# First turn of layer 0: four staging buffers for the weights, loads in order of use, and the first batch's work between the weights' splits

## The diff under test

Four staging buffers (two in each hidden tile) replace two, each with a semaphore of its own. The loads are issued as context, Wk, x, Wq, Wv, Wo. TensorE no longer waits for everything ahead of turn 0: it waits for the identity at k = 0, for two splits (Wk, Wq) at k = 6, for three and the constants at k = 10, and for the fourth at k = 15. Batch 0's context transpose moves to k = 0, its keys to k = 6, its values to k = 10. The splits move to k = 0, 4, 6 and 8, the constants to k = 2. GpSimd makes the identity first and issues the small constant loads after it.

```diff
-        wstage = [hx[i][:].bitcast(F32).rearrange("p m n -> p (m n)")[:, 0:NK * D] for i in range(2)]
+        wstage = [hx[i // 2][:].bitcast(F32).rearrange("p m n -> p (m n)")[:, i % 2 * NK * D:(i % 2 + 1) * NK * D]
+                  for i in range(4)]
-        s_w = [sem("s_w0"), sem("s_w1")]
+        s_w = [sem(f"s_w{n}") for n in range(4)]
-        STAGED = [(io["L0_xattn_Wk"], wk), (io["L0_xattn_Wv"], wv), (io["L0_xattn_Wq"], wq), (io["L0_xattn_Wo"], wo)]
+        STAGED = [(io["L0_xattn_Wk"], wk), (io["L0_xattn_Wq"], wq), (io["L0_xattn_Wv"], wv), (io["L0_xattn_Wo"], wo)]
+        SPLIT_AT = {0: 1, 4: 2, 6: 3, 8: 4}
+        FIRST_CONTEXT = {0: CX_AT, 6: K_AT, 10: V_AT}
...
         def _(sp):
-            for n, (src, _) in enumerate(STAGED):
-                if n >= 2:
-                    sp.wait_ge(s_wlo, n - 1)
-                sp.dma_start(four(wstage[n % 2]), src.rearrange("(k p) n -> p k n", p=P)).then_inc(s_w[n % 2], 16)
+            def load_weight(n):
+                sp.dma_start(four(wstage[n]), STAGED[n][0].rearrange("(k p) n -> p k n", p=P)).then_inc(s_w[n], 16)
...
                     if c is None:
                         sp.dma_start(cx[0:KEYS, :], io["ctx_1024"][b]).then_inc(ld_c, 16)
+                        load_weight(0)
                     hold(res1, b, 0)
                     sp.dma_start(xin[:], x_v[b]).then_inc(ld_x, 16)
+                    if c is None:
+                        for n in range(1, 4):
+                            load_weight(n)
...
         def _(pool):
             prime(pool, [rstd_done, pen_done, cut_done])
+            nc.gpsimd.memset(ident[:], 0.0).then_inc(s_id0, 1)
+            nc.gpsimd.memset(half[:], -0.5).then_inc(s_id0, 1)
+            pool.wait_ge(s_id0, 2)
+            nc.gpsimd.affine_select(out=ident[:], in_=ident[:], compare_op=ALU.not_equal, fill=1.0, base=0,
+                                    pattern=[[-1, P]], channel_multiplier=1).then_inc(s_ident, 1)
...
         def _(act):
-            act.wait_ge(s_const, 96)
...
-            for n, (_, w) in enumerate(STAGED):
-                act.wait_ge(s_w[n % 2], 16 * (n // 2 + 1))
-                nc.scalar.activation(w[0][:].rearrange("p k n -> p (k n)"), wstage[n % 2], ACT.Copy, scale=WS).then_inc(s_whi, 1)
+            def weight_high(n):
+                act.wait_ge(s_w[n], 16)
+                nc.scalar.activation(STAGED[n][1][0][:].rearrange("p k n -> p (k n)"), wstage[n], ACT.Copy, scale=WS)\
+                    .then_inc(s_whi, 1)
+            def constants():
+                act.wait_ge(s_const, 96)
...
-                if c is None:
-                    for n in (CX_AT, K_AT, V_AT):
-                        context(b, n)
                 for k in range(STATIONS):
+                    if c is None:
+                        if k in SPLIT_AT:
+                            weight_high(SPLIT_AT[k] - 1)
+                        if k in FIRST_CONTEXT:
+                            context(b, FIRST_CONTEXT[k])
+                        if k == 2:
+                            constants()
...
         def _(pe):
-            pe.wait_ge(s_setup, 1)
-            pe.wait_ge(s_bias, 4)
-            pe.wait_ge(s_wlo, len(STAGED))
...
                 for k in range(STATIONS):
+                    if c is None and k in FIRST_CONTEXT:
+                        if k == 0:
+                            pe.wait_ge(s_ident, 1)
+                        elif k == 6:
+                            pe.wait_ge(s_wlo, 2)
+                        else:
+                            pe.wait_ge(s_wlo, 3)
+                            pe.wait_ge(s_bias, 4)
+                            pe.wait_ge(s_setup, 1)
+                        context(b, FIRST_CONTEXT[k])
+                    if c is None and k == 15:
+                        pe.wait_ge(s_wlo, 4)
...
         def _(dve):
...
+            def weight_low(n):
+                w = STAGED[n][1]
                 dve.wait_ge(s_whi, n + 1)
-                vec.scalar_tensor_tensor(w[1][:].rearrange("p k n -> p (k n)"), wstage[n % 2], WS,
+                vec.scalar_tensor_tensor(w[1][:].rearrange("p k n -> p (k n)"), wstage[n], WS,
                                          w[0][:].rearrange("p k n -> p (k n)"), ALU.mult, ALU.subtract).then_inc(s_wlo, 1)
...
                 for k in range(STATIONS):
+                    if c is None:
+                        if k in FIRST_CONTEXT:
+                            context(b, FIRST_CONTEXT[k])
+                        if k in SPLIT_AT:
+                            weight_low(SPLIT_AT[k] - 1)
+                        if k == 2:
+                            constants()
```

More of the change, by code:

```diff
@@ L182, in layer0 @@
         s_const = sem("s_const")
-        s_w = [sem("s_w0"), sem("s_w1")]
+        s_w = [sem(f"s_w{n}") for n in range(4)]
         s_whi = sem("s_whi")
         s_wlo = sem("s_wlo")
-        s_id0 = sem("s_id0")
+        s_id0, s_ident = sem("s_id0"), sem("s_ident")
         s_setup = sem("s_setup")
@@ L293, in _ @@
             pool.dma_start(bk[:], io["L0_xattn_bk"]).then_inc(s_const, 16)
-            nc.gpsimd.memset(ident[:], 0.0).then_inc(s_id0, 1)
             nc.gpsimd.memset(kb[0][:], 0.0).then_inc(s_id0, 1)
             nc.gpsimd.memset(kb[1][:], 0.0).then_inc(s_id0, 1)
-            nc.gpsimd.memset(half[:], -0.5).then_inc(s_id0, 1)
             nc.gpsimd.memset(upper[:], 0.0).then_inc(s_id0, 1)
@@ L304, in _ @@
             pool.wait_ge(s_id0, 9)
[L305 to L308, removed]
+            nc.gpsimd.memset(lower[64:P, :], 1.0).then_inc(s_setup, 1)
+            pool.wait_ge(s_setup, 1)
             def turn(b, c, nxt):
@@ L342, in _ @@
             act.sem_inc(x_out.sem, 1)
-            act.wait_ge(s_const, 96)
[L344 to L347, removed]
-            for n, (_, w) in enumerate(STAGED):
-                act.wait_ge(s_w[n % 2], 16 * (n // 2 + 1))
-                nc.scalar.activation(w[0][:].rearrange("p k n -> p (k n)"), wstage[n % 2], ACT.Copy, scale=WS).then_inc(s_whi, 1)
+            def weight_high(n):
[4 more added lines that the diff above has]
+                act.wait_ge(s_const, 96)
+                nc.scalar.activation(gt[:], gates[:], ACT.Tanh).then_inc(s_tanh, 1)
+                act.wait_ge(s_setup, 1)
+                for q in (0, 64):
+                    nc.scalar.activation(bow[q:q + 1, :], hp[0][q:q + 1, :], ACT.Copy, scale=WS).then_inc(s_tanh, 1)
             def turn(b, c, nxt):
@@ L644, in _, with constants @@
                         res1, res2, w1_lo, w2_lo, h_lo, max_done, b2_lo, dv])
[L645 to L657, removed]
+            def constants():
+                dve.wait_ge(s_const, 96)
+                vec.tensor_scalar(bq[:], bq[:], WS, None, ALU.mult).then_inc(s_bias, 1)
+                vec.tensor_scalar(bk[:], bk[:], WS, None, ALU.mult).then_inc(s_bias, 1)
+                dve.wait_ge(s_tanh, 1)
+                vec.tensor_scalar(gs[:, 0:2], gt[:, 0:2], 1 / WS, None, ALU.mult)
+                vec.tensor_scalar(gs[:, 2:4], gt[:, 2:4], 1 / WS, None, ALU.mult).then_inc(s_bias, 1)
+                dve.wait_ge(s_tanh, 3)
+                dve.wait_ge(s_setup, 1)
+                for q in (0, 64):
+                    ins = vec.scalar_tensor_tensor(bow[q + 32:q + 33, :], hp[0][q:q + 1, :], WS, bow[q:q + 1, :], ALU.mult,
+                                                   ALU.subtract)
+                ins.then_inc(s_bias, 1)
+            def weight_low(n):
+                w = STAGED[n][1]
                 dve.wait_ge(s_whi, n + 1)
-                vec.scalar_tensor_tensor(w[1][:].rearrange("p k n -> p (k n)"), wstage[n % 2], WS,
+                vec.scalar_tensor_tensor(w[1][:].rearrange("p k n -> p (k n)"), wstage[n], WS,
                                          w[0][:].rearrange("p k n -> p (k n)"), ALU.mult, ALU.subtract).then_inc(s_wlo, 1)
-            dve.wait_ge(s_bias, 4)
-            dve.wait_ge(s_setup, 1)
             def turn(b, c, nxt):
@@ L712, in context @@
                         wait(dve, k_ps, d, 1)
+                        if d == 0:
+                            dve.wait_ge(s_bias, 2)
+                            dve.wait_ge(s_setup, 1)
                         vec.tensor_tensor(kf[:], four(bS[:, 0:NG * KEYS]), bk[:].unsqueeze(2).to_broadcast([P, NG, KEYS]), ALU.add)\
```

## The program it belongs to

```python
# layer 0: x and ctx_1024 (8, 120, 512), 16 heads of 32, top 12 of 120 keys kept per query
q = layernorm(x) @ Wq.T + bq
k = ctx_1024 @ Wk.T + bk
v = ctx_1024 @ Wv.T + bv
rel = einsum('bhqd,bhkd->bhqk', q, k) / sqrt(32)
rel = where(rel < 12th largest of the row, -inf, rel)
x = x + tanh(g_xattn[0]) * ((softmax(rel) @ v) @ Wo.T + bo)
x = x + tanh(g_ffn[0]) * expert_mlp(layernorm(x))      # one expert per batch element
# layer 1: another attention and MLP, untouched by the change
```

## Where the time went without the edit

| | us |
|---|---|
| median of 3 runs | 3014.2 (3013.12 to 3018.76) |
| the profiled execution's own time | 3012.48 |
| its span in the trace | 3010.7 |
| TensorE matmul busy | 2602.1 (86%) |
| VectorE busy | 1780.0 (59%) |
| ScalarE busy | 1523.5 (51%) |
| GpSimd busy | 769.1 (26%) |

### One profiled run, no edit

The page is one execution under the profiler, slowest core; times in us unless marked ns, Lnnn a source line. Parts: engine busy times, 40 slices in busy tenths (PEclk is TensorE's granted clock), DMA queues, the critical chain, the costliest instruction groups (busy, mean ns, idle before and its releaser), DMA issues. The chain is left out here.

```text
span 3010.7 us, 45293 instructions
## 1 busy us (share of the span) xinstructions
PE 2602.1 (86%) x15456; PEld 1476.2 (49%) x15456; DVE 1780.0 (59%) x4630; ACT 1523.5 (51%) x4179; POOL 769.1 (26%) x980
## 2 busy tenths in 40 slices
PE   3789999999999999992388989989899898998988
PEld 1545455554545464541255464544645446454453
DVE  3668585867676766752365464654646556465552
ACT  2556474746474656552654363533535345353452
POOL 1808071625445361700010100201002020020200
PEclk8699999999999999996599999999999999999999
DMA  2030313122131404044200000000000000000000
GB/s 84 1 123 22 113 45 101 58 87 71 64 95 35 124 15 127 14 133 155 72 1 18 15 1 18 15 18 15 1 18 15 18 15 9 10 15 18 15 1 14
DMA packets 66964, 134.85 MB, mean 45 GB/s; under 512 B 8137, under 2 KB 9161, under 8 KB 64688
## 3 DMA queue, kind: packets, MB, share of 16 engines
q1 hardware_dynamic: 62032, 123.23, 12.9%
q10 hardware_dynamic: 4224, 8.39, 0.8%
q0 software_dynamic: 480, 0.34, 0.1%
HBM read 106.77 MB, written 16.78 MB: 41 GB/s over the span
## 5 line engine op out<-in xcount | busy, mean ns | idle before, releaser
L321 POOL TENSOR_SCALAR ex<-sc,top 128x120 f32<-128x120 f32 x512 | 358.5, 716 | 354.4 <-DVE top L766 324.5
L415 ACT ACTIVATE ex<-ex,nb 128x120 f32<-128x120 f32 x512 | 195.6, 383 | 78.1 <-POOL ex L325 76.2
L1210 POOL TENSOR_TENSOR l_rstd<-l_vare,l_half 128x1 f32<-128x1 f32 x64 | 40.8, 638 | 623.9 <-DVE l_vare L1647 623.9
L482 PE MATMUL bM<-w2xh,hxh 128*128 128x512 f16 x512 | 197.8, 386 | 0.0
L1350 ACT ACTIVATE l_ex<-l_sc,l_nb 128x120 f32<-128x120 f32 x512 | 195.7, 383 | 4.1
L483 PE MATMUL bM<-w2xl,hxh 128*128 128x512 f16 x512 | 197.4, 386 | 0.0
L484 PE MATMUL bM<-w2xh,hxl 128*128 128x512 f16 x512 | 196.6, 384 | 0.0
L325 POOL TENSOR_TENSOR ex<-ex,sc 128x480 f32<-128x480 f32 x128 | 157.9, 1234 | 10.7
L1318 ACT ACTIVATE l_qkth<-l_bT 128x512 f16<-128x512 f32 x128 | 76.4, 597 | 144.9 <-PE l_bT L1529 144.9
L561 PE MATMUL bP<-ident,ex 128*120 128x128 f32 x512 | 86.4, 296 | 57.9 <-ACT pt L424 29.3
L403 ACT ACTIVATE sc<-bS 128x480 f32<-128x480 f32 x128 | 72.7, 568 | 124.3 <-PE bS L484 124.0
(11 more groups left out here) (432 smaller groups left out, 7919.4 us busy)
## 6 DMA issues: line engine op xcount, KB each, us to landing
w1r<-w SPq DMA_DIRECT2D x128, 256.0 KB, 2.7
w2r<-w SPq DMA_DIRECT2D x128, 256.0 KB, 2.7
xin<-x SPq DMA_DIRECT2D x8, 1024.0 KB, 5.7
xb<-xr SPq DMA_DIRECT2D x8, 1024.0 KB, 4.8
mid<-xb ACTq DMA_DIRECT2D x8, 1024.0 KB, 4.4
l_xin<-mid SPq DMA_DIRECT2D x8, 1024.0 KB, 5.6
out<-l_xo SPq DMA_DIRECT2D x8, 1024.0 KB, 4.3
l_xo<-L_ffn_w_fc SPq DMA_DIRECT2D x2, 1024.0 KB, 6.7
```

Source lines behind the costliest of these rows:

```text
L321: ins = nc.gpsimd.tensor_scalar(ex[i % 2][:, j, :], sc[i % NSC][:, j, :], top2[i % NSC][:, j, TOP - 9:TOP - 8], LOWEST, ALU.is_lt, ALU.mult)
L415: ins = nc.scalar.activation(ex[i % 2][:, j, :], ex[i % 2][:, j, :], ACT.Exp, bias=nb[:, i % 2, j:j + 1], scale=EXP0, accum_out=rsum[:, i ...
L482: mm(out, lhs(0), rhs(0), start=(k == 0), stop=False)
```

## Forecast, written ahead of the run

The prediction took TensorE to be bound by what precedes it at the start. First scores at 28 + 6.9 + 16 = 51 us instead of 71.65 gain about 20.5, less one microsecond for splits: 2994.5 us, range 2985 to 3005.

## Measured

Run time went down by 0.74%.

| | before | after |
|---|---|---|
| median of all runs | 3013.66 us (4 runs) | 2992.43 us (4 runs, 2989.66 to 2995.31) |
| ratio to the kernel before | | 0.9926, 95% interval 0.9909 to 0.9944 |
| profiled execution, span | 3010.7 us | 2989.0 us |
| TensorE, VectorE, ScalarE, GpSimd busy | 2602.1, 1780.0, 1523.5, 769.1 | 2606.0, 1780.1, 1523.0, 769.0 |

The change makes the kernel about 21 us (0.7%) faster. Each engine is busy for as long as before, to within 4 us, so what went away is waiting.

What follows compares the result with a forecast made beforehand.

Steps and rivals of the forecast that it cites:

- That nothing overlaps the first turn's start: First turn's start: no overlap with earlier work, so what it loses should come off the end almost one for one.
- The estimate that the statistics would start near 12 us: First batch's LayerNorm: VectorE's first split ends near 12 us and the statistics start there instead of at 44.13.
- The estimate of 51 us for the first scores: First scores' copy: 28 + 6.9 + 16 = 51 us instead of 71.65, a gain of about 20.5.
- 28 us for the last high part of the transposed x: First batch: statistics near 12, then 11.6 us as before, plus constants (about 2) and one split (2.3), gives 28.
- the keys' and values' products (6.9): TensorE, after the transposed x: keys' and values' products take 6.9 us, as in the kernel before.
- the queries and scores (16): After the keys' and values' products: queries and first scores take 16 us, as before (55.68 to 71.65).
- one more microsecond: Queries' stage: one microsecond taken off the gain for splits that delay the queries' low parts.
- That the clock would take nothing in the likeliest case: First turn on TensorE: the sum to 2994 to 2995 us has no term for the granted clock.
- its strongest loss: After the early burst: half clock costs keys, values, queries about 15 us, first attention 15 more; 3024 us.
- the total of 2994.5 us: Whole kernel: 2994.5 us, range 2985 to 3005; chances 0.90 faster, 0.07 within 0.2%, 0.03 slower.
- The lesser risk: First turn's start: small constants land late behind five large loads and hold ScalarE and VectorE; near 3002 us.
- removed waiting: Weight loads at the start: the change removes two loads' wait for a free staging buffer; no separate size given.

## Afterwards

### Why the prediction was right, and where two of its steps missed

**The main cause.** The change takes 21.2 us off (3013.66 to 2992.43, ratio 0.9926, 95% interval 0.9909 to 0.9944), because the first turn's chain starts while the weights are still being loaded and split. LayerNorm's statistics of the first batch start at 12.05 us instead of 44.13, and the first scores are copied at 47.00 instead of 71.65. The store of the first finished batch is issued 20.3 us earlier and that of the last batch 20.2 us earlier. The kernels in between show the same link between the first scores and the total:

| what the kernel has of the change | statistics, us | first scores, us | median, us |
|---|---|---|---|
| nothing (before) | 44.13 | 71.65 | 3013.66 |
| the loads and buffers, work ahead of the stations as before | 39.37 | 67.39 | 3009.81 |
| all but the splits' places | 26.14 | 59.05 | 3004.23 |
| all but the order of the loads | 23.37 | 58.10 | 3004.84 |
| all, with two staging buffers | 11.89 | 47.09 | 2992.96 |
| all | 12.05 | 47.00 | 2992.43 |

(Beside the four in the middle, the kernel before had medians of 3014.6 us, and of 3015.0 beside the one without the splits' places.)

No part that was tried brings the whole. From one kernel to the next, the first scores come 4.26 us earlier by the loads and buffers (71.65 to 67.39), 8.34 by moving the context's work, the constants and TensorE's waits (to 59.05), and 12.05 by moving the splits (to 47.00). The loads without the placing gained about 5 us of the total. The placing without the order of the loads gave up 12 of the 21, and so did all the rest without the splits' places: in all these traces VectorE's statistics stand in its queue behind whichever split or context is late. The places of the context's work and of the constants, the earlier identity, and TensorE's later waits were not undone one by one.

**That nothing overlaps the first turn's start, so a saving there comes off the end: right for 20.3 of 24.65 us.** The first scores moved by 24.65, the first batch's store by 20.3 and the last batch's by 20.2. So it was not almost one for one, as the prediction had it.

**The estimate that the statistics would start near 12 us: right.** Wk's split began at 6.88 us (landing estimated at 8), x landed at 11.6 (estimated 12), the last weight at 20.3 (estimated 22), and the statistics started at 12.05.

**The estimate of 51 us for the first scores: the step that was too long, by 4 us.** It came to 28 us for the last high part of the transposed x, which the trace has at 26.43: the constants and the split inside this stretch made it 2.8 us longer (14.38 instead of 11.55), not 4.3. It then laid the keys' and values' products (6.9) and the queries and scores (16), as the kernel before had them, end to end, 22.9 us; they took 20.6 (26.43 to 47.00). Most of this difference of 2.3 us is TensorE's clock. In the kernel before, the first of the queries' 48 matmuls start some 0.4 us apart, until the clock comes up at about 60.3 us, and all 48 take 11.97 us. In the changed kernel the clock comes up at 29.9 us, during the keys' products, and the 48 start 0.22 us apart and take 10.36 us. So 1.6 us came from the clock; the price of 16 us had a piece at the low clock in it. Another 0.2 us came from the keys' matmuls, which start at 26.18 us, ahead of the last high part of x, and 0.5 us from the stretch between the queries and the scores. The splits inside the queries' stage, for which one more microsecond was set aside, did not hold TensorE: its 48 matmuls follow one another without a gap.

**That the clock would take nothing in the likeliest case: the second missed step, of the other sign.** Call lead the time by which an instruction starts earlier than the same one in the kernel before. Between 84.50 and 147.20 us of the changed kernel the lead shrinks from 24.66 to 20.49 us (in the kernel before, the same work lies between 109.16 and 167.69). In the largest piece, 2.25 us, the same matmuls ran at a granted clock of 1.00 in the kernel before and, up to about 91.5 us, at 0.50 in the changed one, and the wait for them was 2.40 against 4.66 us. With 102 extra matmuls of 512 columns, from 46.6 to 110.4 us, the clock stood at 1.00 there and the wait was 2.39. The other 1.9 us go behind it, between 122.21 and 140.51 us, where three more waits for TensorE or for what hangs on it are longer than before (8.14, 3.37 and 4.55 us instead of 6.96, 3.00 and 4.15); there too the clock came back later in the work, at 129.0 us against 149.1, 20.1 us apart where the work was 22.4 apart.

TensorE was not idle when the clock came back late at the first place: it was busy for 3.00 us of every 3 from 82 us on, and the clock was back near 91.5 us; in the kernel before it was back near 111.5, only 20 us later, although all work stood 24.66 us later. The prediction named the clock for its strongest loss, with a price of 30 us. Half of that, the keys, values and queries at half speed, did not happen: only the first part of the keys' products ran at the low clock (0.10 us apart for 120 columns), as it had before the change. The other half, 15 us in the attention behind them, measured 4.35.

The seven profiled executions agree on what a late clock costs. The output tile's matmuls stand between two copies of scores (110.23 and 115.61 us in the kernel before); the clock's return is worked out from the granted clock of stretches of 3 us:

| kernel | clock back, us after the first of the two copies | wait for TensorE before the second | lead at the first scores | lead at the first store |
|---|---|---|---|---|
| before | 1.3 | 2.40 | | |
| the loads and buffers alone | 1.8 | 2.60 | 4.26 | 3.8 |
| all but the splits' places | 1.5 | 2.45 | 12.60 | 12.4 |
| all but the order of the loads | 5.6 | 4.49 | 13.55 | 9.0 |
| all, with two staging buffers | 6.1 | 4.74 | 24.56 | 19.9 |
| all | 5.9 | 4.66 | 24.65 | 20.3 |
| all, with 102 extra matmuls | at 1.00 there already | 2.39 | 24.84 | 23.8 |

Where the clock was back early, at most 0.5 us of the lead was lost; where it was back late, 4.3 to 4.7. The Trainium skill ("TensorE: Matmul & The Clock Gate", under "What's actually happening") says that "the default state is throttled, and activity releases the throttle". The traces agree as to the two levels, 0.50 and 1.00, and with the extra matmuls the upper one held; but in the changed kernel an engine shown as busy 3.00 us of every 3 worked on at 0.50 from 82 to 91.5 us. What makes the return early or late is not settled. When the clock fell does not decide it: it fell at 50.5 us in the changed kernel and at 54.3 with two buffers, and came back at 91.5 and 91.8. The three kernels that lose have one trace each, so how much of it is chance isn't settled either.

**So the total of 2994.5 us was close by luck, because two errors nearly cancel:** the first scores came 4 us earlier than estimated, and the 1 us set aside for the splits was not needed; against that, 4.35 us were lost to the clock, which had no term in the sum.

**The lesser risk, that the small constants land late behind the large loads: it did not happen.** The last one took 6.9 us from its issue and was used at 11.68 us, while the last weight landed at 20.3; before the change it had taken 6.5 us. The Trainium skill ("DMA: Bandwidth & Descriptors", "Queues, rings and completion order") says that each DMA engine takes turns between the queues it has work for. The trace agrees: the constants on the GpSimd queue did not wait for the 5 MB on SyncE's. On one queue the order did count: with the weights first, x was the sixth load instead of the third and landed near 21 us instead of 11.6.

**The staging buffers were given a part that they do not have.** The prediction listed the loads that wait for a buffer as removed waiting. With two buffers and everything else changed the time was 2992.96 us against 2992.43 with four: a weight that is split late may also be loaded late. The two held loads took 5.2 and 5.8 us and landed 9.5 and 7.8 us before their splits (issued at 12.00 and 24.02, split from 26.75 and 37.59).

### What to carry to other kernels

When a kernel starts with loads, conversions of weights and the first tile's own work, list for each engine the first instruction that waits, and order loads and conversions by first use; the loads alone gave 5 us here, loads and placing together 21. Before buying staging buffers, compare when a held load would land with when it is first read. A saving ahead of a stage in which TensorE's clock changes level should be carried through that stage in the trace, with the distance between the two kernels read at several fixed instructions, since part of it can be lost there.

### What the runs showed of the hardware

- The column of the granted clock says 1.00 for the stretches from 25 to 35 us of the kernel after, but the keys' matmuls of 120 columns start 0.10 us apart from 26.18 to 29.9 us, which is 1.2 GHz, and only then 0.05 us apart. Before the first change of level in a run, the spacing of the matmuls is the better witness. The kernel before shows the same from 33.45 to 36.3 us.
- Issuing a DMA takes SyncE longer when much is in flight. With 5 MB asked for by the fifth large load at 3.88 us, the issue instructions of the fifth large load and of the next context took 2.60 and 3.93 us; with two buffers the same two took 0.37 and 0.46 us. In this kernel nothing waited for SyncE then.
- More work on TensorE can make a kernel faster: some 100 matmuls of 512 columns that nobody reads took 3.5 us off the time to the first store.
- The second layer is the same in all kernels, but between its first and its last load it took 1250.1 to 1250.8 us in four profiled executions and 1252.9 to 1253.0 in the three others (the loads alone, two staging buffers, the extra matmuls). Whether this goes with the kernel or with the execution is not shown, with one trace of each. Either way it is more than some of the differences measured here, and a reason to read a change of the first turn at the first store as well as at the end.
